# Expert FFN tiles of 128 slots in place of 256, two first-layer PSUM banks per tile in flight

**Profiler page.** How to read it: one execution, slowest core, us unless ns; L and a number is a source line. 1 busy time by engine, 2 the same in 40 slices (tenths; PEclk the granted TensorE clock), 3 DMA queues, 4 the chain that set the end, 5 groups by cost and what they waited for, 6 DMA issues and landing times. The chain is left out here.

```text
span 3313.9 us, 88385 instructions
## 1 busy us (share of the span) xinstructions
PE 2660.5 (80%) x27112; PEld 2237.9 (68%) x27113; DVE 1764.4 (53%) x5025; ACT 1562.5 (47%) x3988; POOL 1354.2 (41%) x1556
## 2 busy tenths in 40 slices
PE   3231899999999485888888888857875999999994
PEld 2231799999998353666666666645654999999984
DVE  4454233332333385999999999965662333232331
ACT  2221233333333364899999999952221333333331
POOL 3465444444444344122222222212664444444442
PEclk9999999999999798999999999986667999999997
DMA  6664233333333387444444444415651333333334
GB/s 184 140 136 88 42 51 46 50 48 48 50 46 48 89 208 174 84 91 90 91 90 91 91 91 90 90 46 133 145 116 28 46 51 46 49 49 47 51 46 130
DMA packets 455906, 275.85 MB, mean 83 GB/s; under 512 B 273815, under 2 KB 433944, under 8 KB 455706
## 3 DMA queue, kind: packets, MB, share of 16 engines
q1 hardware_dynamic: 380698, 158.23, 22.1%
q0 software_dynamic: 75136, 116.72, 19.1%
HBM read 167.97 MB, written 115.19 MB: 85 GB/s over the span
## 5 line engine op out<-in xcount | busy, mean ns | idle before, releaser
L1014 DVE SCALAR_TENSOR_TENSOR ffn_hT<-ffn_psH,ffn_hT 128x512 f16<-128x512 f32 x544 | 376.4, 692 | 1024.6 <-ACT ffn_hT L987 1022.8
L954 PE MATMUL ffn_psH<-ffn_xT,const_w 128*128 128x256 f16 x6528 | 739.0, 273 | 3.1 <-DVE ffn_xT L1007 3.1
L968 PE MATMUL ffn_psY<-const_w,ffn_hT 128*128 x6528 | 734.9, 273 | 0.0
L906 POOL DMA_INDIRECT scratch_acc<-ffn_y,ffn_entry x272 | 437.0, 1607 | 674.7 <-ACT ffn_y L996 631.5
L954 PEld LDWEIGHTS ffn_psH<-ffn_xT,const_w 128*128 x6528 | 640.3, 98 | 80.2 <-issue 4.3
L968 PEld LDWEIGHTS ffn_psY<-const_w,ffn_hT 128*128 128x128 f16 x6528 | 638.7, 98 | 72.3
L1623 ACT ACTIVATE att_prob<-att_psS,att_shift 128x192 f32<-128x192 f32 (+1 forms) x2048 | 594.3, 398 | 16.7 <-DVE att_shift L1652 16.7
L987 ACT ACTIVATE ffn_hT<-ffn_psH 128x512 f16<-128x512 f32 x544 | 325.1, 598 | 352.5 <-PE ffn_psH L954 352.5
L1570 PE MATMUL att_psT<-const_ident,att_prob 128*128 128x128 f32 x2048 | 329.1, 283 | 148.0 <-DVE att_probT L1659 132.2
L996 ACT ACTIVATE ffn_y<-ffn_psY,ffn_entry 128x256 f32<-128x256 f32 x272 | 114.2, 471 | 634.9 <-PE ffn_psY L968 634.9
L1570 PEld LDWEIGHTS att_psT<-const_ident,att_prob 128*128 128x128 f32 x2048 | 214.9, 141 | 228.6 <-DVE att_probT L1659 164.9
(11 more groups left out here) (162 smaller groups left out, 3108.4 us busy)
## 6 DMA issues: line engine op xcount, KB each, us to landing
att_k<-scratch_ks SPq DMA_DIRECT2D x192, 96.0 KB
att_v<-scratch_vs POOLq DMA_DIRECT2D x128, 136.0 KB, 2.8
att_v<-scratch_vs POOLq DMA_DIRECT2D x64, 272.0 KB, 4.9
route_w<-in_L_ffn_W SPq DMA_DIRECT2D x16, 1024.0 KB, 13.0
scratch_xn<-route_xn SPq DMA_DIRECT2D x32, 512.0 KB, 14.3
scratch_acc<-route_x SPq DMA_DIRECT2D x32, 512.0 KB, 11.2
att_q<-scratch_qs SPq DMA_DIRECT2D x768, 16.0 KB, 1.9
scratch_vs<-qkv_vrow SPq DMA_DIRECT2D x16, 544.0 KB, 4.4
```

The costliest lines, as they stand in the source:

```text
L906: pool.indirect_dma_start(out=acc_d[:, :], in_=y[b][:, h, :], in_offset=None, compute_op=ALU.add, out_offset=bass.IndirectOffsetOnAxis(ap= ...
L954: ins = pe.matmul(psH[f2][:, f * SLOTS:(f + 1) * SLOTS], w1[:, wh, k * FFN + col:k * FFN + col + P], xT[b][xh][:, k, :], start=(k == 0 and ...
L968: ins = pe.matmul(psY[b][:, h * D:(h + 1) * D], hT[b][hh][:, f, h * P:(h + 1) * P], w2[:, wh, f * D:(f + 1) * D], start=(f == 0 and (wh, h ...
L1014: dve.scalar_tensor_tensor(hT[b][1][:, 2 * f2:2 * f2 + 2, :].rearrange("p f n -> p (f n)"), psH[f2][:, :], 0.0, hT[b][0][:, 2 * f2:2 * f2 ...
```

**Starting point.**

| what | value |
|---|---|
| median of 3 runs | 3322.63 us (3309.67 to 3330.82) |
| the profiled execution's span | 3313.9 us |
| TensorE matmul busy | 2660.5 us (80%) |
| VectorE busy | 1764.4 us (53%) |
| ScalarE busy | 1562.5 us (47%) |
| GpSimd busy | 1354.2 us (41%) |
| first-layer matmuls (L954) | 6528 |
| second-layer matmuls (L968) | 6528 |
| scatter-adds of 128 rows (L906) | 272 |

**Computes.**

```python
# x: (4, 2048, 256) float32; 8 experts, hidden size 1024, top 2
x = x + 0.5 * ffn(layernorm(x)); x = x + attention(layernorm(x)); x = x + 0.5 * ffn(layernorm(x))
def ffn(x, Wr, W1, W2):
    probs = softmax(xf @ Wr)
    topk_probs, topk_experts = top_k(probs, 2)
    for e in range(8):
        ...   # gate of each token for e; at most cap tokens are taken
        h = relu(xf[idx] @ W1[e]) @ W2[e]
        y = y.at[idx].add(g[:, None] * h)
```

**Patch.** A tile has 128 slots, so `HALVES` is 1 and the loops over halves run once. A PSUM bank holds four blocks of the hidden layer instead of two, and each of the two tiles in flight has two banks of its own.

```diff
-SLOTS = 256
+SLOTS = 128
 HALVES = SLOTS // P
 TILES = (TOK * TOP_K + EXPERTS * (SLOTS - 1)) // SLOTS
 FULL_TILES = TOK * TOP_K // SLOTS
...
-    psH = [m.ps(f"psH{f}") for f in range(PAIRS_F)]
+    psH = [[m.ps(f"psH{b}{f}") for f in range(QUADS)] for b in two]
...
-                for f2 in range(PAIRS_F):
-                    pe.wait_ge(h_hi[f2], n)
-                    pe.wait_ge(h_lo[f2], n)
-                    for f in two:
-                        col = (2 * f2 + f) * P
+                for f4 in range(QUADS):
+                    pe.wait_ge(h_hi[b][f4], i)
+                    pe.wait_ge(h_lo[b][f4], i)
+                    for f in range(4):
+                        col = (4 * f4 + f) * P
                         for k in range(KD):
                             for wh, xh in terms:
-                                ins = pe.matmul(psH[f2][:, f * SLOTS:(f + 1) * SLOTS],
+                                ins = pe.matmul(psH[b][f4][:, f * SLOTS:(f + 1) * SLOTS],
                                                 w1[:, wh, k * FFN + col:k * FFN + col + P], xT[b][xh][:, k, :],
...
-                    ins.then_inc(hidden[f2], 1)
+                    ins.then_inc(hidden[b][f4], 1)
                 if follows(n, 1):
                     turn_tokens(i + b, 1 - b)
                 pe.wait_ge(y_ready[b], i)
-                for h in two:
+                for h in halves:
                     for f in range(KF):
-                        if h == 0 and f % 2 == 0:
-                            pe.wait_ge(h_hi[f // 2], n + 1)
-                            pe.wait_ge(h_lo[f // 2], n + 1)
+                        if h == 0 and f % 4 == 0:
+                            pe.wait_ge(h_hi[b][f // 4], i + 1)
+                            pe.wait_ge(h_lo[b][f // 4], i + 1)
                         for wh, hh in terms:
                             ins = pe.matmul(psY[b][:, h * D:(h + 1) * D], hT[b][hh][:, f, h * P:(h + 1) * P],
                                             w2[:, wh, f * D:(f + 1) * D],
...
-                for f2 in range(PAIRS_F):
-                    act.wait_ge(hidden[f2], n + 1)
-                    act.activation(hT[b][0][:, 2 * f2:2 * f2 + 2, :].rearrange("p f n -> p (f n)"),
-                                   psH[f2][:, :], ACT.Relu).then_inc(h_hi[f2], 1)
+                for f4 in range(QUADS):
+                    act.wait_ge(hidden[b][f4], i + 1)
+                    act.activation(hT[b][0][:, 4 * f4:4 * f4 + 4, :].rearrange("p f n -> p (f n)"),
+                                   psH[b][f4][:, :], ACT.Relu).then_inc(h_hi[b][f4], 1)
```

More of the change, by code:

```diff
@@ L823, in ffn_phase @@
     two = range(2)
-    PAIRS_F = KF // 2
+    QUADS = KF // 4
+    halves = range(HALVES)
     wanted = [m.sb(f"wanted{b}", [P, HALVES, 2], I32) for b in two]
@@ L842, in ffn_phase @@
     x_in, added = c[f"x_in{which}"], c[f"added{which}"]
-    hidden = [m.sem(f"hidden{f}") for f in range(PAIRS_F)]
-    h_hi = [m.sem(f"h_hi{f}") for f in range(PAIRS_F)]
-    h_lo = [m.sem(f"h_lo{f}") for f in range(PAIRS_F)]
+    hidden = [[m.sem(f"hidden{b}{f}") for f in range(QUADS)] for b in two]
+    h_hi = [[m.sem(f"h_hi{b}{f}") for f in range(QUADS)] for b in two]
+    h_lo = [[m.sem(f"h_lo{b}{f}") for f in range(QUADS)] for b in two]
     def tile_loop(eng, body, between=None):
@@ L980, in tokens_hi @@
                 act.wait_ge(turned[b], i + 1)
-                act.activation(xT[b][0][:, :, :].rearrange("p k n -> p (k n)"), psT[:, :],
+                act.activation(xT[b][0][:, :, :].rearrange("p k n -> p (k n)"), psT[:, 0:KD * SLOTS],
                                ACT.Copy).then_inc(xT_hi[b], 1)
             def tile(n, i, b):
-                for f2 in range(PAIRS_F):
-                    act.wait_ge(hidden[f2], n + 1)
-                    act.activation(hT[b][0][:, 2 * f2:2 * f2 + 2, :].rearrange("p f n -> p (f n)"),
-                                   psH[f2][:, :], ACT.Relu).then_inc(h_hi[f2], 1)
+                for f4 in range(QUADS):
+                    act.wait_ge(hidden[b][f4], i + 1)
+                    act.activation(hT[b][0][:, 4 * f4:4 * f4 + 4, :].rearrange("p f n -> p (f n)"),
+                                   psH[b][f4][:, :], ACT.Relu).then_inc(h_hi[b][f4], 1)
                 if follows(n, 1):
@@ L1006, in tokens_lo @@
                 dve.wait_ge(xT_hi[b], i + 1)
-                dve.tensor_tensor(xT[b][1][:, :, :].rearrange("p k n -> p (k n)"), psT[:, :],
+                dve.tensor_tensor(xT[b][1][:, :, :].rearrange("p k n -> p (k n)"), psT[:, 0:KD * SLOTS],
                                   xT[b][0][:, :, :].rearrange("p k n -> p (k n)"),
@@ L1011, in tile @@
             def tile(n, i, b):
-                for f2 in range(PAIRS_F):
-                    dve.wait_ge(h_hi[f2], n + 1)
+                for f4 in range(QUADS):
+                    dve.wait_ge(h_hi[b][f4], i + 1)
                     dve.scalar_tensor_tensor(
-                        hT[b][1][:, 2 * f2:2 * f2 + 2, :].rearrange("p f n -> p (f n)"), psH[f2][:, :], 0.0,
-                        hT[b][0][:, 2 * f2:2 * f2 + 2, :].rearrange("p f n -> p (f n)"),
-                        ALU.max, ALU.subtract).then_inc(h_lo[f2], 1)
+                        hT[b][1][:, 4 * f4:4 * f4 + 4, :].rearrange("p f n -> p (f n)"), psH[b][f4][:, :], 0.0,
+                        hT[b][0][:, 4 * f4:4 * f4 + 4, :].rearrange("p f n -> p (f n)"),
+                        ALU.max, ALU.subtract).then_inc(h_lo[b][f4], 1)
                 if follows(n, 1):
```

**Forecast.** TensorE's sequencer was taken to bound the changed kernel: 7.7 us per tile, 1016 us for 132 tiles, 274 more per FFN and some 550 in both, giving 3870 us, with a range of 3620 to 4090.

**After the run.** The kernel now needs 18.1% more time.

| what | before | after |
|---|---|---|
| median of 4 runs | 3322.51 us (3309.67 to 3330.82) | 3921.16 us (3911.61 to 3927.52) |
| the profiled execution's span | 3313.9 us | 3919.1 us |
| mean granted clock in the profiled span | 0.945 | 0.950 |
| first-layer matmuls (L954, now L955) | 6528 of 256 columns | 12672 of 128 columns |
| second-layer matmuls (L968, now L969) | 6528 | 6336 |

The kernel became slower: the ratio is 1.1813, with a 95% interval of 1.1779 to 1.1848. The 264 scatter-adds are 132 tiles of 128 slots in each FFN, as forecast, and 3% of the slots were saved.

A forecast was written before the change was run, and what follows sets the result against it.

The forecast's parts named there:

- The limit: TensorE's sequencer, hidden under 5.24 us of first-layer streaming before, becomes the limit over 2.7 us of streaming.
- The step that failed: First-layer matmuls per tile stay 48, nearly doubling over the phase; each takes TensorE's sequencer 93 ns.
- The distance of 139 ns: Between address operations on TensorE's sequencer, with one and a half matmuls each; taken as its own pace, not a full queue.
- The terms of the tile: Sequencer time per 128-slot tile: expert number 0.9 us, first layer 4.4, second about 1.9, transposes and waits about 0.5.
- The other side: Back pressure sets the sequencer's pace, 55 ns possible, streaming stays limit: about 3290 us; chance of over 1% faster 0.06.
- Evictions, gathers and scatters: Work around the FFN matmuls: keeps its number per 128 slots and has slack at the 7.7 us tile period.

**Why the prediction was right in the time and the limit, and wrong in what is counted.**

The main cause of the 599 us is the address arithmetic on TensorE's sequencer. Weights are addressed through a register, and the sequencer does 32 address operations for the first layer of a tile, however many slots the tile has. With tiles half as large there are nearly twice as many operations, and with the operations of both layers taken away, by constant addresses, the changed kernel took 3335.6 us in place of 3921.2.

- The limit. The prediction said that the sequencer's pace, hidden under 5.24 us of streaming before, would stand over 2.7 us of streaming and set the period. That held: the first layer took 4.28 us, with 48 matmuls of 64 columns in place of 128 it took 4.26, and without address operations 2.68.
- The step that failed. "The number of first-layer matmuls per tile stays 48, so over the phase it nearly doubles, and each needs its instructions from TensorE's sequencer", at 93 ns per matmul. Twice the matmuls in the kernel of 256 slots, with the address operations left at 32 per tile, took 3328.9 us beside 3319.3: they cost nearly nothing. Raising only the operations from 32 to 48 per tile in the changed kernel, with the 48 matmuls as they were, took the first layer from 4.28 to 6.3 us and the kernel to 4637 us, some of it for a second read of the expert number. The price is 0.13 us per operation, not 93 ns per matmul. That the sum came out owes something to luck: the changed kernel has the same 1.5 matmuls per operation as the one before, so both ways of counting give about the same first layer (4.4 us as predicted, and 4.2 from 32 times 0.13).
- The distance of 139 ns was read as the sequencer's own pace because it was shorter than the 163 ns in which the array uses up one and a half matmuls. That was right: tiles of 128 slots with the same four banks, where the array is not the limit, show 139 ns again. With two banks it is 130, as the sequencer then has two waits for a bank fewer per first layer, each some 0.1 us.
- The terms of the tile, predicted and then measured on the sequencer: first layer 4.4 us, and 4.5 measured together with the transposes; second layer 1.9 and 2.3; the expert number 0.9 and 1.0. The pace of the second layer was about right: some 0.34 of its 2.3 us is the wait for VectorE's eviction of the second bank (an estimate from the distances in the trace), which the prediction had put into 0.5 us for transposes and waits. What it left out is the loop of two tiles, which comes round after every second tile and makes it 0.47 us longer. The sum was 7.7 and is 7.99, and with 132 tiles as forecast the kernel came 51 us above the forecast of 3870, inside 3620 to 4090.
- The other side, 3290 us if streaming stayed the limit, was too low even for streaming. It took 56 ns for a matmul of 128 columns, where the attention matmuls that it started from (90 ns for 192 columns, 30 for 64) give 60 on average; 55.8 were measured, so that was not the miss. Without address operations the small tile took 5.77 us, more than half of the old tile's 10.91, and the saved 3% of slots did not pay for that: the kernel was 0.6% slower than before (1.0056, from 1.0026 to 1.0085).
- Evictions, gathers and scatters were said to have slack. For the array that held: from 500 to 900 us it waited for no other engine. The sequencer, which sets the period, did wait for the eviction of the second bank, the 0.34 us above. The two banks for each tile were no part of the loss as a whole: tiles of 128 slots with the old four shared banks took 3957.9 us, 37 more than the full change.

The trace shows 46 ns of busy time for an address operation that comes round every 130 ns. The Trainium skill, Perfetto Trace Analysis, section "Per-instruction lifecycle", says that for an instruction of the sequencer alone only the execution is in the profile, with fetch, decode and the wait outside it. The trace agrees with that rule; which part fills the other 84 ns no run here separates.

What stays open: how many matmuls fit behind one operation before they cost something (one or two do at 124 ns; three were passed in 165 ns while the array needed 168), and why the first router ended 24 us earlier than in the kernel before, in the profiled executions. Reading the expert number ahead of time was not tried.

**What to carry to other kernels.**

Before tiles are made smaller, count what a tile costs TensorE's sequencer, operation by operation: register-addressed operands have a price per address and tile (0.13 us here), not per column, and it is free only as long as the streaming behind it is longer. Read the distance between the first and the last start of such operations in the trace, not their busy time, and compare it with the streaming time that will remain. Where one address serves several matmuls in a row, or the address is constant, small matmuls cost little more than their columns: 96 of 128 columns took 5.37 us here, where 48 of 256 took 5.24.

**What the runs showed of the hardware that was not expected.**

An address operation on TensorE's sequencer comes round every 129 to 130 ns on average, whether one or one and a half matmuls with their loads follow it, while its busy time is 46 ns. A wait for a bank between two of them makes 124 ns into 230. Pairs of a weight load and a matmul of 128 columns, all of them with a load of their own, ran at 55.8 ns with constant addresses and at 55.9 ns with one address operation for three pairs. The Trainium skill, TensorE: Matmul & The Clock Gate, section "Back-to-back issue gap", gives about 81 ns for such pairs in a sustained stream; here the measurement decides, and 55.8 is what the section "Wait — 56ns, not 53.3ns?", gives for matmuls of 128 columns in a row. Reading one number from SBUF into a register of that sequencer, with the waits for tokens and bank that stand behind it, took 1.0 us of it, from 611.2 to 612.2 in the trace, of which 0.3 us are shown as the load. A second such read in each tile, in the kernel with 48 operations, made the idle time of the array before a tile 0.7 us longer (1.10 us in place of 0.42).
